# A deformable convolution and expert layer on one core: the first stage's constants and clearing stores in pieces, and an addition done by accumulating transposes

**Trace summary.** How to read it: one execution, slowest core, us unless ns; L and a number is a source line. 1 busy time by engine, 2 the same in 40 slices (tenths; PEclk the granted TensorE clock), 3 DMA queues, 4 the chain that set the end, 5 groups by cost and what they waited for, 6 DMA issues and landing times.

```text
span 3177.2 us, 50725 instructions
## 1 busy us (share of the span) xinstructions
PE 2776.4 (87%) x14480; PEld 2142.8 (67%) x14480; DVE 2616.1 (82%) x8220; ACT 1639.0 (52%) x3241; POOL 1828.8 (58%) x1908
## 2 busy tenths in 40 slices
PE   1999878899999999999999999974999999999955
PEld 1666556666666766666766676653788888887844
DVE  2667579999999999999999999987788888875655
ACT  0344355555555555555655555555555555542234
POOL 0000067776677777777777777734677777775400
PEclk9999989999999999999999999986999999999976
DMA  5666489999999999999999999974677777777689
GB/s 160 176 178 174 129 344 409 386 409 410 407 403 407 402 403 400 408 404 401 405 402 401 406 405 403 403 278 158 215 241 245 242 236 238 242 230 223 213 354 371
DMA packets 355854, 1010.24 MB, mean 318 GB/s; under 512 B 57004, under 2 KB 79276, under 8 KB 355468
## 3 DMA queue, kind: packets, MB, share of 16 engines
q0 software_dynamic: 215808, 759.59, 60.7%
q1 hardware_dynamic: 139788, 247.66, 25.5%
HBM read 859.65 MB, written 147.42 MB: 317 GB/s over the span
## 4 chain that ended last, share of the span: by engine, by line
DMA 32%; PE 24%; DVE 18%; issue 9%; POOL 9%; ACT 5%; SPq 2%; POOLq 0%; ACTq 0%; DVEq 0%
DMA patch<-patch_table,index 27%; DVE banks L868 9%; PE banks L1195 6%; PE banks L1314 6%; PE banks L1326 5%; DVE blend L868 5%; POOL patch L522 4%; POOL results L540 4%; DMA out_y<-res 3%; ACT banks L622 2%; PE banks L1285 2%; PE banks L1303 1%; POOL patch_table L532 1%; ACT zsh L577 1%; PE banks L1278 1%
## 5 line engine op out<-in xcount | busy, mean ns | idle before, releaser
L522 POOL DMA_INDIRECT patch<-patch_table,index x1296 | 1226.2, 946 | 881.1 <-DVE bnmv L880 405.3
L1249 PE MATMUL banks<-samp,wdcn 128*128 128x256 f32 x5184 | 1227.9, 380 | 0.0
L868 DVE SCALAR_TENSOR_TENSOR banks<-patch,weight,banks 128x256 f32<-128x256 f32 x2592 | 1114.6, 482 | 82.7 <-ACT banks L622 44.2
L1249 PEld LDWEIGHTS banks<-samp,wdcn 128*128 128x128 f32 x5184 | 936.0, 191 | 100.8
L622 ACT ACTIVATE banks<-patch,weight 128x256 f32<-128x256 f32 x1296 | 618.5, 478 | 677.9 <-DMA patch<-patch_table,index 491.5
L1236 PE MATMUL banks<-ident,blend 128*128 128x128 f32 x2592 | 479.7, 294 | 133.2 <-DVE blend L868 102.7
L868 DVE SCALAR_TENSOR_TENSOR blend<-patch,weight,banks 128x256 f32<-128x256 f32 x1296 | 560.3, 473 | 0.0
L1236 PEld LDWEIGHTS banks<-ident,blend 128*128 128x128 f32 x2592 | 262.9, 141 | 440.1 <-issue 335.8
L540 POOL DMA_INDIRECT results<-yrow,dest_i x320 | 325.6, 1018 | 158.7 <-issue 85.0
L629 ACT ACTIVATE samp<-banks 128x512 f32<-128x512 f32 x648 | 375.3, 579 | 39.9 <-PE banks L1249 39.5
L532 POOL DMA_INDIRECT patch_table<-tok,to_row x288 | 276.8, 961 | 158.8 <-issue 84.4
(11 more groups left out here) (162 smaller groups left out, 2365.9 us busy)
## 6 DMA issues: line engine op xcount, KB each, us to landing
xrow<-patch_table SPq DMA_DIRECT2D x160, 258.0 KB
ygot<-results SPq DMA_DIRECT2D x72, 512.0 KB, 7.1
w2b<-in_experts SPq DMA_DIRECT2D x80, 384.0 KB, 3.7
patch_table<-xn SPq DMA_DIRECT2D x48, 576.0 KB, 3.4
patch<-patch_table,index POOLq DMA_INDIRECT x1296, 9.0
w1s<-in_experts SPq DMA_DIRECT2D x80, 256.0 KB
xin<-in_x SPq DMA_DIRECT2D x48, 384.0 KB, 3.9
xx<-in_x SPq DMA_DIRECT2D x36, 512.0 KB, 5.9
```

What stands on the lines that cost most here:

```text
L522: pool.indirect_dma_start(patch[:, n % SLOTS, :], None, table[0:ENTRIES], bass.IndirectOffsetOnAxis(ap=index[:, tile, k:k + 1], axis=0),). ...
L868: ins = nc.vector.scalar_tensor_tensor(blend[:, t % 2, j] if c == CORNERS - 1 else acc, patch[:, n % SLOTS, c * C:(c + 1) * C], weight[:, ...
L1249: last = nc.tensor.matmul(cv_ps[g % 2][:, m], wdcn[:, h, k, m * P:(m + 1) * P], samp[:, t % 2, h], start=(k == 0 and h == 0 and m == 0), s ...
```

**Timings so far.**

| what | value |
| --- | --- |
| time, median of 3 runs | 3175.26 us (3174.59 to 3181.05) |
| the profiled execution's own time | 3179.03 us |
| its span in the profile | 3177.2 us |
| PE, DVE, ACT, POOL busy | 2776.4, 2616.1, 1639.0, 1828.8 us |
| PE busy in 0 to 32, 32 to 60, 60 to 90, 130 to 200 us | 5.19, 0.00, 16.83, 67.19 us |
| PE busy in 2180 to 2220 and 2260 to 2300 us | 16.39, 37.95 us |

**Task.**

```python
x = x + deform_conv_bn_relu(ln_over_channels(x))     # 3x3, offsets and masks from a 3x3 convolution
t = tokens(x)                                        # 18432 tokens of 256
t = t + moe(ln(t))                                   # 8 experts, two chosen per token, itself t + sum gate * expert
x = pixels(t)
```

**Modification.** The sample grids, the weights of the convolution and the other constants are no longer loaded ahead of everything: the identity is loaded first, the offset convolution's weights behind the first two groups of pixels, and 14 other constants two at a time in steps 1 to 7. The zero frame is stored in steps 8 and 9, and the spare tail in 13 pieces from step 10 on. Each of TensorE, ScalarE and VectorE waits for the constants at their first use. SyncE's loop over the groups is unrolled. In stage three's steps 0 to 7 VectorE no longer adds the input; TensorE transposes the convolution's result and the input into the same PSUM places, accumulating, so 16 transposes stand for eight. SyncE loads the next group's tokens after these transposes and not after the addition.

```diff
+                sp.dma_start(ident[:], ident_in).then_inc(ident_loaded, 16)
                 load(0, 0)
                 load(1, 1)
-                for dst, src in ((ident[:], ident_in), (fold[:], fold_in), (gy[:], grid_y), (gx[:], grid_x),
...
-                    sp.dma_start(dst, src).then_inc(consts_in, 16)
-
-                sp.wait_ge(zeroed, 1)
+                sp.wait_ge(woff_zeroed, 1)
                 for h in range(HALVES):
                     sp.dma_start(woff[:, h, :, :, 0:OFFS].rearrange("p a b j -> p (a b) j"),
-                                 w_off[:, h]).then_inc(consts_in, 16)
-                sp.dma_start(boff[0:OFFS, :], b_off).then_inc(consts_in, 16)
-
-                for b in range(B):
+                                 w_off[:, h]).then_inc(woff_loaded, 16)
+                sp.dma_start(boff[0:OFFS, :], b_off).then_inc(woff_loaded, 16)
+                sp.dma_start(fold[:], fold_in).then_inc(woff_loaded, 16)
+
+                def load_consts(i):
+
+                    for dst, src in ((before[:], before_in), (gy[:], grid_y), (gx[:], grid_x), (iota[:], iota_in),
+                                     (rowat[:], first_in), (sums[:], sums_in), (block_end[:], block_end_in),
+                                     (token_at[:], token_in), (row_at[:], row_in), (rws[:], router), (bdcn[:], b_dcn),
+                                     (gam[:], gamma), (bet[:], beta), (wdcn[:], w_dcn))[2 * i:2 * i + 2]:
+                        sp.dma_start(dst, src).then_inc(consts_in, 16)
+
+                def zero_frame(b):
...
-                for n in range(0, spare.shape[0], P):
+                def zero_spare(i):
+                    n = i * P
...
-                with sp.Fori(0, GROUPS // 2 - 1) as q:
-                    for s in range(2):
-                        store_patches(2 * q + s, s)
-                        sp.wait_ge(x_transposed, 2 * q + s + 1)
-                        load(2 * q + s + 2, s)
-                for s in range(2):
-                    store_patches(GROUPS - 2 + s, s)
+                for i in range(GROUPS):
+                    store_patches(i, i % 2)
+                    if i + 2 < GROUPS:
+                        sp.wait_ge(x_transposed, i + 1)
+                        load(i + 2, i % 2)
+                    if i == 0:
+                        sp.wait_ge(zeroed, 1)
+                    if 1 <= i <= CONSTS // 2:
+                        load_consts(i - 1)
+                    if i in (8, 9):
+                        zero_frame(i - 8)
+                    if 10 <= i < 10 + -(-spare.shape[0] // P):
+                        zero_spare(i - 10)
...
-                            sp.wait_ge(x1_done, s + 1)
+                            sp.wait_ge(x1_transposed, s + 1)
                             load_tokens(s + 2)
...
-                        if q == 0 and entering:
+                        if q == 0 and entering and s >= FIRST:
                             add_x(s)
...
-                pe.wait_ge(consts_in, 16 * CONSTS)
+                pe.wait_ge(ident_loaded, 16)
...
                 for i in range(2 * ZLAG):
+                    if i == ZLAG:
+                        pe.wait_ge(woff_loaded, 16 * (HALVES + 2))
                     image_step(i, i % 2)
...
                 def x1_to_tokens(g):
-                    pe.wait_ge(x1_done, g + 1)
+                    if g >= FIRST:
+                        pe.wait_ge(x1_done, g - FIRST + 1)
+                    else:
+                        pe.wait_ge(relu_done, g + 1)
+                        pe.wait_ge(x_in[g % 2], (g // 2 + 1) * 16)
                     if g > 0:
                         pe.wait_ge(base_done, g)
                     for t in range(MT):
                         for h in range(HALVES):
-                            last = nc.tensor.transpose(t1_ps[:, t, h * P:(h + 1) * P], kept[g][:, h, t * P:(t + 1) * P], ident[:])
+                            parts = (kept[g],) if g >= FIRST else (kept[g], xx[:, g % 2])
+                            for n, part in enumerate(parts):
+                                last = nc.tensor.matmul(t1_ps[:, t, h * P:(h + 1) * P], part[:, h, t * P:(t + 1) * P], ident[:],
+                                                        is_transpose=True, start=(n == 0), stop=(n == len(parts) - 1))
                     last.then_inc(x1_transposed, 1)
```

More of the change, by code:

```diff
@@ L275, in build_metaformer @@
         f_ps = [banks[:, 2 * s:2 * s + 2, :] for s in range(2)]
+        ident_loaded = sem("ident_loaded")
+        woff_zeroed = sem("woff_zeroed")
+        woff_loaded = sem("woff_loaded")
         consts_in = sem("consts_in")
@@ L363, in build_metaformer @@
         res_out = [sem(f"res_out{s}") for s in range(2)]
-        CONSTS = 19
+        CONSTS = 14
         def conv_of(g, m):
@@ L377, in load @@
                     sp.dma_start(xin[:, s], x[:, :, bass.ds(i * GP, GP)]).then_inc(x_loaded[s], 16)
+                sp.dma_start(ident[:], ident_in).then_inc(ident_loaded, 16)
                 load(0, 0)
                 load(1, 1)
-                for dst, src in ((ident[:], ident_in), (fold[:], fold_in), (gy[:], grid_y), (gx[:], grid_x),
-                                 (iota[:], iota_in), (before[:], before_in), (rowat[:], first_in), (sums[:], sums_in),
-                                 (block_end[:], block_end_in), (token_at[:], token_in), (row_at[:], row_in), (wdcn[:], w_dcn),
-                                 (rws[:], router), (bdcn[:], b_dcn), (gam[:], gamma), (bet[:], beta)):
-                    sp.dma_start(dst, src).then_inc(consts_in, 16)
-                sp.wait_ge(zeroed, 1)
+                sp.wait_ge(woff_zeroed, 1)
                 for h in range(HALVES):
                     sp.dma_start(woff[:, h, :, :, 0:OFFS].rearrange("p a b j -> p (a b) j"),
-                                 w_off[:, h]).then_inc(consts_in, 16)
-                sp.dma_start(boff[0:OFFS, :], b_off).then_inc(consts_in, 16)
-                for b in range(B):
+                                 w_off[:, h]).then_inc(woff_loaded, 16)
[8 more added lines that the diff above has]
+                def zero_frame(b):
                     r0 = b * ENT_Y
@@ L555, in _ @@
             def _(act):
-                act.wait_ge(consts_in, 16 * CONSTS)
                 def pad(i):
@@ L593, in masks @@
                     nc.scalar.activation(mask[:, tiles], om[:, tiles, 2 * TAPS:], ACT.Sigmoid).then_inc(masks_done, 1)
+                deviation(0)
                 act.wait_ge(zeroed, 1)
-                deviation(0)
                 for i in range(ZLAG):
@@ L599, in _ @@
                     pad(i)
+                act.wait_ge(woff_loaded, 16 * (HALVES + 2))
                 for i in range(ZLAG, GROUPS - 1):
@@ L639, in conv_result @@
                     last.then_inc(cres_done, 1)
+                act.wait_ge(consts_in, 16 * CONSTS)
                 act.wait_ge(places_done, 1)
@@ L739, in _ @@
             def _(dve):
-                nc.vector.memset(zeros[:], 0.0)
                 for n, value in enumerate((LN_C_EPS, LN_T_EPS, BN_EPS)):
                     nc.vector.memset(eps[:, n:n + 1], value)
-                nc.vector.memset(woff[:], 0.0)
                 nc.vector.memset(boff[:], 0.0)
+                nc.vector.memset(woff[:], 0.0).then_inc(woff_zeroed, 1)
+                nc.vector.memset(zeros[:], 0.0)
                 for h in range(HALVES):
@@ L752, in _ @@
                 nc.vector.memset(ones16[:], 1.0)
-                dve.wait_ge(consts_in, 16 * CONSTS)
-                nc.vector.tensor_copy(before16[:], before[:])
                 LN1 = 3
@@ L849, in _ @@
                         offsets_out(i - ZLAG - 2)
+                    if i == IMG_GROUPS:
+                        dve.wait_ge(consts_in, 16 * CONSTS)
+                        nc.vector.tensor_copy(before16[:], before[:])
                     if i > IMG_GROUPS + 2 * ZLAG + 1:
@@ L1227, in _ @@
                 offset_sum(GROUPS - 1)
+                pe.wait_ge(consts_in, 16 * CONSTS)
                 def transpose_samples(t):
```

**Estimate beforehand.** The prediction took stage one to bound the kernel, since no gather starts before it ends. From 3175.3 us it took 44 us gained there and added 4 us lost in the router steps: 3135 us, within 3120 to 3150.

**Outcome.** Change in run time: -0.79%.

The changed kernel takes 3151.91 us (median of four runs, 3150.97 to 3152.67), beside 3176.25 us for the kernel before: a ratio of 0.9921, 95% interval 0.9904 to 0.9938. It is faster by 24.3 us, as forecast in sign, and the time lies outside the range. The span of its profiled execution is 3150.6 us.

What follows compares the result with a forecast made beforehand.

Steps and rivals of the forecast that it cites:

- as forecast in sign: Whole kernel: the change makes it faster, chance 0.96; the same 0.02, slower 0.02.
- Stage one bounds the whole: Start of the gathers: GpSimd starts none before stage one is over, at 405.3 us, so shortening stage one shortens the whole.
- TensorE's start at about 6 us and the third group at about 19 us: Start of stage one: first transposes at about 6 us, third pixel group at about 19 instead of 66.10, gaining 47 us.
- TensorE's idle time of 38 us ahead of the third group: Start of the kernel before: TensorE idles 38.12 us while SyncE issues clearing stores, the spare tail's alone for 17.18 us.
- I take 3 us back: Stage one, steps 1 to 22: constants and clearing stores return behind loads with time to spare, cutting 47 us to 44.
- The way to the other side: Stage one: pieces ahead of loads cost 2.5 us in each of 22 steps, starving TensorE 55 us; kernel 3190 us.
- The convolution's weights as one stall: Stage one: the convolution's weights, the largest piece loaded among the pixel groups, should cost one stall.
- The addition's removal moving the token transposes forward by about 1.15 us: Router steps: dropping VectorE's addition of 1.22 us lets TensorE's token transposes start about 1.15 us earlier.
- The doubled transposes costing 1.7 us a step, 4 us lost in all: Router steps: doubling eight transposes of 1.7 us loses about 0.5 us in six steps, some 1 in the first two.

**Why the prediction was wrong.**

The main cause of the outcome: the early start gained 48.4 us, and the four stores of the frame's columns, now between the groups' loads, took nearly half of it back. A column is 97 rows of 2 KB. While one is stored, the DMA share is 0.07 and 26 GB/s move, about one engine of 16; the next group's stores and its load, issued behind it, are held up (one issue took 8.82 us for 0.36), TensorE waited 18.4 us for pixels behind the columns, and it ran the work behind these waits in part at a granted clock of 0.50. With each column stored as 96 rows and one, nothing else changed, the kernel took 3130.05 us and not 3151.91, and the first gather started at 359.8 and not at 381.7 us.

The Trainium skill states the rule, in "DMA: Bandwidth & Descriptors", section "Why a DMA increments its semaphore by 16 and not by 1": a copy runs on the largest number of engines up to 16 that divides the slowest dimension of both its sides, so a tile of 96 partitions runs on 16 and one of 127 on one. 97 is prime like 127, and the trace agrees: a share of 0.07 with 97 rows, 0.96, 1.00 and 0.69 in the windows across the same steps with 96 and one.

Point by point:

- Stage one bounds the whole: right. The first gather starts 23.6 us sooner and the kernel is 24.3 us faster.
- TensorE's start at about 6 us and the third group at about 19 us, a gain of 47 us: right (5.05 and 17.73 us, 48.4 gained).
- TensorE's idle time of 38 us ahead of the third group, in the kernel before, was read as SyncE issuing clearing stores, above all the spare tail's 17.18 us: wrong, and with it the price of the columns stayed out of the sum. With the columns alone split in the kernel before, the third group came 27.6 us sooner, the tail's issue took 8.37 us and the kernel 3148.46 us for 3177.89. The issues were long because something ahead of them was slow; the DMA share beside them (0.07 from 32 to 44 us) shows it, and it stands in no step of the prediction.
- "I take 3 us back" for constants and clearing stores in steps 1 to 22: the step of the sum that failed. 24.8 us came back (48.4 less 23.6). Of these 21.9 were the columns; what is left, 2.9 us, is about what was forecast, since without them the wait for the first gather fell by 45.5 us where 44 was forecast.
- The way to the other side, 2.5 us lost in each of the 22 steps because the pieces stand ahead of the loads in one queue: right in the queue, wrong in the spread. But for the 3.54 us of the next point the loss fell behind two steps, those of the frame, and it went with the columns' row count and not with the order: with the columns split TensorE waited 3.0 us in the same stretch.
- The convolution's weights as one stall: right. In the changed kernel they cost one wait of 3.54 us. Moved from step 7 to step 18 they brought a stall of 5.7 us there, and the kernel took 3157.39 us; the columns' waits stayed.
- The addition's removal moving the token transposes forward by about 1.15 us: right (the wait ahead of them fell from 2.30 to 1.17 us).
- The doubled transposes costing 1.7 us a step, 4 us lost in all: wrong in size. In the step compared they cost 1.15 us, because the longer run of TensorE ends at the full clock: a transpose takes 0.42 us in its first part, at 1.2 GHz, and 0.27 in its second, at 2.4. From the batch norm's aggregation to the ninth step's rank matmuls the change lost 0.41 us (98.40 for 97.99). Alone, this part of the change left that stretch at 97.93 us and the kernel at 3174.69 us for 3177.89.

The two misses partly cancelled, by luck: about 20 us too much gain in stage one, 3.6 us too much loss in the router steps.

**What to carry to other kernels.**

In these traces a long issue of a DMA marks the one that was held up, not the one that holds it up: look at the DMA share beside it, and where it stands at one engine's worth (0.07 here), look for a copy ahead whose row count doesn't divide by 16. Such a copy is cheap in bytes (194 KB a column here) and dear in a queue that also feeds the critical engine: with one odd row split off each column, the kernel before gained 29.4 us (3177.89 less 3148.46), no less than the 24.3 us of the whole rearrangement. Before an operation is moved to another engine to fill its idle time, ask at which clock that engine runs there: here the added transposes ran in part at the higher clock (0.27 us for 0.42) and cost less than the eight before them (1.15 us for 1.62).

**What the runs showed that was not expected.**

Splitting a store of 97 rows into 96 and one, four times, moved the start of the first gather by 21.9 us in the changed kernel (381.7 to 359.8) and by 27.8 us in the kernel before (405.3 to 377.5). Starvation of TensorE by pixels also cost clock: in the changed kernel the granted clock fell to 0.50 between 76 and 80 us and between 92 and 96 us, having been 1.00 before the wait.
